# The attention values moved one place down TensorE's order, behind the next V products

**Profile.** One profiled execution on the slowest core, in us unless ns is written; L12 is line 12 of the kernel. 1 busy time (PEld: TensorE's weight loads), 2 busy tenths in 40 slices (PEclk: granted clock), 3 DMA queues, 4 the chain that ended last, 5 costly groups with the idle time before them and its releaser, 6 DMA issues. The chain is left out here.

```text
span 2405.0 us, 44732 instructions
## 1 busy us (share of the span) xinstructions
PE 2360.3 (98%) x17062; PEld 2102.4 (87%) x17062; DVE 1364.9 (57%) x1982; ACT 366.5 (15%) x556; POOL 610.4 (25%) x408
## 2 busy tenths in 40 slices
PE   7999999999999999999999789999999999999998
PEld 5999998989999999999999678888888888888887
DVE  4345454545545454545454666666676676666664
ACT  3011111111101011111111111111111111111111
POOL 1112121111212121111121043333333333333333
PEclk9999999999999999999999889999999999999999
DMA  6311111110101111111110165555555555555563
GB/s 207 98 46 40 49 40 49 37 51 29 59 29 54 35 44 44 44 44 43 46 40 29 45 174 185 186 191 185 196 188 186 183 191 187 193 191 186 182 191 121
DMA packets 174432, 259.57 MB, mean 108 GB/s; under 512 B 30580, under 2 KB 113524, under 8 KB 174196
## 3 DMA queue, kind: packets, MB, share of 16 engines
q1 hardware_dynamic: 174396, 259.07, 33.0%
HBM read 172.74 MB, written 86.25 MB: 108 GB/s over the span
## 5 line engine op out<-in xcount | busy, mean ns | idle before, releaser
L809 PE MATMUL qkv_ps<-y_hi,w_hi 128*128 128x256 f32 x2048 | 577.6, 282 | 0.8 <-POOL y_lo L419 0.8
L809 PE MATMUL qkv_ps<-y_lo,w_hi 128*128 128x256 f32 x2048 | 571.9, 279 | 0.0
L809 PE MATMUL qkv_ps<-y_hi,w_lo 128*128 128x256 f32 x2048 | 571.4, 279 | 0.0
L1201 PE MATMUL ffn_ps<-signs,conv_lo 128*128 128x512 f32 x1024 | 401.2, 392 | 0.0
L1201 PE MATMUL ffn_ps<-signs,conv_hi 128*128 128x512 f32 x1024 | 401.0, 392 | 0.0
L809 PEld LDWEIGHTS qkv_ps<-y_hi,w_hi 128*128 128x128 f32 x2048 | 385.0, 188 | 4.5 <-POOL y_lo L419 1.0
L809 PEld LDWEIGHTS qkv_ps<-y_lo,w_hi 128*128 128x128 f32 x2048 | 385.0, 188 | 1.5
L809 PEld LDWEIGHTS qkv_ps<-y_hi,w_lo 128*128 128x128 f32 x2048 | 384.9, 188 | 0.0
L1043 POOL TENSOR_TENSOR win_lo<-win,win_hi 128x1032 fp32r<-128x1032 f32 x64 | 169.4, 2648 | 637.9 <-ACT win_hi L1068 637.9
L419 POOL TENSOR_TENSOR y_lo<-y_sum,y_hi 128x512 fp32r<-128x512 f32 x128 | 162.6, 1291 | 650.9 <-ACT y_hi L484 650.9
L1143 DVE SCALAR_TENSOR_TENSOR result<-ffn_ps,scale_sb,x_res 128x512 f32<-128x512 f32 x128 | 147.0, 1149 | 156.8 <-PE ffn_ps L1201 156.8
(11 more groups left out here) (135 smaller groups left out, 3340.4 us busy)
## 6 DMA issues: line engine op xcount, KB each, us to landing
x_sb<-in_x_dram SPq DMA_DIRECT2D x64, 512.0 KB, 3.1
x_res<-in_x_dram SPq DMA_DIRECT2D x64, 512.0 KB, 4.2
x_d<-x SPq DMA_DIRECT2D x64, 512.0 KB, 3.0
win<-x_d SPq DMA_DIRECT2D x512, 64.0 KB, 2.8
x_res<-x_d SPq DMA_DIRECT2D x64, 512.0 KB, 5.2
out_dram<-result SPq DMA_DIRECT2D x64, 512.0 KB, 3.0
vals_d<-vals SPq DMA_DIRECT2D x64, 256.0 KB, 2.2
vals_in<-vals_d SPq DMA_DIRECT2D x64, 256.0 KB, 3.1
```

Source lines behind the costliest of these rows:

```text
L809: last = pe.matmul(qkv_ps[i % 2][:, half * 2 * P:(half + 1) * 2 * P], w[:, h, cols], y[:, slot, h, :], start=(n == 0), stop=(n == 3 * HC - 1))
L1201: last = pe.matmul(ffn_ps[b][:, :], m[:, c, p].rearrange("p g o -> p (g o)"), signs[:, p, b * BANK:(b + 1) * BANK], start=(n == 0), stop=( ...
```

**Timings so far.**

| what | us |
| --- | --- |
| time, median of 3 | 2407.14 |
| time of the profiled execution | 2406.72 |
| span of the profiled execution | 2405.0 |
| TensorE matmuls busy | 2360.3 (98%) |
| TensorE weight loads busy | 2102.4 (87%) |
| VectorE busy | 1364.9 (57%) |
| GpSimd busy | 610.4 (25%) |
| ScalarE busy | 366.5 (15%) |

**Reference program.**

```python
y = einsum('boi,bih->boh', agg_w, x) + agg_b[:, :, None]     # per-sample mixing of the 64 rows
qkv = y @ w_qkv.T + b_qkv                                    # 1024 -> 3 * 512, 8 heads of 64
q, k, v = split(qkv, 3)
scores = einsum('bhfc,bhtc->bhft', k, q)
scores = where(causal, scores, -10000.0)
attn = softmax(scores, axis=-2)
vals = einsum('bhft,bhfc->bhtc', attn, v)
x = x + vals @ w_o.T + b_o
# second half, not touched: grouped convolution of x (9 taps), then a 1024 x 1024 product with +-1 weights, added to x
```

**Modification.** In TensorE's program for one step, `values` of the first pair moves from ahead of the second `mix_x` to behind the first V product, and `values` of the second pair from ahead of the second V product to behind it. No other engine's program changes, and no instruction is added or removed.

```diff
@@ -890,8 +890,6 @@
                         qk_part(q, 2, slot)
                     if live(q, QUADS):
                         qk_part(q, 3, slot)
-                    if live(q - 1, QUADS):
-                        values(*pair(q - 1, 0))
                     if isinstance(q, int) and q == QUADS:
                         turn_wo(4, 5)
                     if live(q + 1, QUADS):
@@ -899,9 +897,11 @@
                     if live(q, QUADS):
                         v_part(q, 0, slot)
                     if live(q - 1, QUADS):
-                        values(*pair(q - 1, 1))
+                        values(*pair(q - 1, 0))
                     if live(q, QUADS):
                         v_part(q, 1, slot)
+                    if live(q - 1, QUADS):
+                        values(*pair(q - 1, 1))
```

**Estimate beforehand.** The prediction took TensorE to bound the attention part. Waits of 1.1 us in 30 steps, 33 us, and perhaps 1 us in the last step, on top of 2407 us, gave 2441 us, range 2427 to 2454.

**Effect.** Slower: a run takes 1.4% more time than it did.

With the change the kernel takes 2439.86 us (median of 4 runs, 2437.75 to 2442.48) against 2407.47 us (median of 4 runs) before: a ratio of 1.0135, with an interval of 1.0119 to 1.0151. It is about 32 us slower. The profiled execution's span went from 2405.0 to 2437.1 us.

What follows compares the result with a forecast made beforehand.

Steps and rivals of the forecast that it cites:

- TensorE bounds the attention part: Attention part: costliest Q and K projection group waited only 0.8 us in all, so hardly any idle time to gain from.
- The chain: VectorE to GpSimd: 3.60 us from transposes' start to bias add's, then 3.97 us to the end of y's low half.
- The wait per step: TensorE before each next step: done at 745.5, starts at 746.6, so waits 1.1 us; steps 1 to 30 give 33 us.
- The last step: Last step, where wo transposes no longer cover the turning of the second pair: may add 1 us.
- The way to the other side: Bias add or rounding starts sooner, 7.6 us and signals hide behind 6.7 us of matmuls: 2407 us; chance of faster 0.02.

**Why the prediction was right, and where it was not.**

The main cause of the 32 us: the first pair's attention values now end about 7.5 us later in each step, VectorE's transposes of the second pair wait for them because both use the one buffer `probs_t`, and the bias add of the next quad's y stands behind those transposes in VectorE's queue; so the low half of y, which opens TensorE's next step, comes 0.9 us after TensorE is free, and TensorE starts 1.1 us late. TensorE's idle time in front of that product rose from 0.8 to 31.2 us. With the bias add put ahead of the transposes the changed kernel took 2409.2 us, with a second buffer for the turned probabilities 2409.7 us, against 2406.7 us for the kernel before. The change as it stands took 2439.9 us, and with only the second pair's values moved the kernel took 2407.0 us.

- TensorE bounds the attention part, and the order could gain nothing: right. Between 104 and 1340 us its matmuls were busy all 1236.0 us before and 1207.1 us after.
- The chain, said to be 3.60 us from the start of the transposes to that of the bias add and 3.97 us from there to the end of the low half: it measured 3.62 and 3.94 us.
- The wait per step, said to be 1.1 us: in one step of the trace the second values start at 717.91 and take 1.02 us to the next product where nothing waits, so TensorE was free at 718.93; it started at 720.01, 1.08 us later. Thirty of these are 32.4 us; the scores of the last step start at 1387.53 instead of 1355.41 us, 32.1 us later, which is all of the growth. (Counted from the first Q/K product, which this execution reached 1.2 us sooner, it is 33.3 us.) (The profile's idle time of 1.0 us is smaller since it counts from a modelled end of the values.)
- The last step, said to cost perhaps 1 us more: wrong, a term of about 0. Together with the 33 us of waits it made 2441 us of a time that measured 2439.9. From its scores to the first matmul of the second half it took 29.54 us before and 29.53 after. The waits there swapped places: TensorE's transposes of the output weights (wo) waited 9.0 us instead of 1.0, values 4.4 instead of 12.4.
- The way to the other side, a chain hidden behind 6.7 us of matmuls: it did not happen, as neither the bias add nor the rounding to high and low parts started sooner than their rows said.
- Not in the prediction: ScalarE's copy of the first values stands ahead of the high part of y and waits for these values too. It cost nothing in the changed kernel, where the bias add came later still (the copy began at 712.32, the high part at 716.65), but with either cure it is what holds the low half, 2.9 us before TensorE needs it.
- What the prediction took for granted and did not argue: that TensorE's clock would stay. It did, 1.00 between 104 and 1340 us before and after. That was no matter of course: with the first values one V product further back (one run), TensorE waited 3.85 and 2.18 us per step, the clock went down to half, and matmuls were busy 80 us longer, on top of 184 us more of idle time. The Trainium skill, "TensorE: Matmul & The Clock Gate", section "What's actually happening", says that the gate sets the clock by how busy the engine has been recently, and that 1.2 GHz is its idle state. Both traces agree: gaps of 1.0 us left the clock at 1.00, while behind the gap of 3.85 us it was 0.58 for the 1.8 us of the second values and 0.50 in the gap of 2.18 us that followed.

**What to carry to other kernels.**

When an instruction moves later on the busiest engine, look for the buffer that it frees, for who waits for that buffer, and above all for what stands behind the waiting instruction in its in-order queue: the loss here came from a bias add that had nothing to do with the values. Compare, from the moved instruction's end, the length of that chain with the work that the busy engine still has behind it; 7.8 us with its signals against 6.7 us gave 33 us of waits where 32 were measured. Moving the queued work ahead of the waiting instruction, or one more buffer, brought the same order to within 3 us of the kernel before. Look at the other engines' queues as well: ScalarE's had a second, shorter path from the same values.

**What the runs showed of the hardware that was not expected.**

- Waits cost more than their length once they take TensorE's clock down: with the first values one V product further back, 184 us more of idle time per execution brought some 80 us of slower matmuls with them (matmuls busy 2440.2 us for 2360.3, one run), while 31 waits of 1.0 us brought nearly none (2361.7 us).
- The releaser in the weight loads' row misled. It named the V output for 34.6 us of idle time, while the matmuls' row named the low half of y. In one step of the trace the second V output ended at 719.81 and the low half at 719.87, so the two could not be told apart by time there; with the V output left behind the transposes and only the bias add moved, both waits went, and TensorE started the next step before the second V output began. Where the rows of weight loads and matmuls of one product differ, the matmuls' row was the right one here.
